# Identity products in TensorE's gaps around the turns of a four-layer sequence kernel, and one layer's embedding products moved into the layer before

**Trace summary.** One profiled execution on the slowest core, in us unless ns is written; L12 is line 12 of the kernel. 1 busy time (PEld: TensorE's weight loads), 2 busy tenths in 40 slices (PEclk: granted clock), 3 DMA queues, 4 the chain that ended last, 5 costly groups with the idle time before them and its releaser, 6 DMA issues.

```text
span 269.2 us, 5349 instructions; the slowest of 8 cores (265.3 to 269.2 us)
## 1 busy us (share of the span) xinstructions
PE 223.9 (83%) x1842; PEld 173.2 (64%) x1842; DVE 184.3 (68%) x319; ACT 131.3 (49%) x218; POOL 115.3 (43%) x120
## 2 busy tenths in 40 slices
PE   7599769886969896889879898849886996898984
PEld 7486657654645455578859743439765975777863
DVE  1476765487973136449787293379987996999962
ACT  2343432645025864154432365697739638576510
POOL 4560021320000002113021160679999997999940
PEclk9899968999998999879999999797999799799999
DMA  5999987000000000000000000695000000000002
GB/s 142 298 269 282 297 306 232 17 0 1 2 0 2 0 2 0 0 2 1 2 0 1 0 2 5 148 290 189 1 2 2 1 2 0 4 0 2 2 0 78
DMA packets 9145, 17.42 MB, mean 65 GB/s; under 512 B 1744, under 2 KB 3792, under 8 KB 9120
## 3 DMA queue, kind: packets, MB, share of 16 engines
q1 hardware_dynamic: 8448, 17.01, 21.6%
q10 hardware_dynamic: 672, 0.09, 0.3%
HBM read 16.54 MB, written 0.56 MB: 64 GB/s over the span
## 4 chain that ended last, share of the span: by engine, by line
PE 47%; DVE 20%; issue 11%; ACT 10%; POOL 6%; DMA 2%; DVEq 2%; ACTq 0%; SPq 0%; POOLq 0%
PE psum L365 6%; PE psum L1372 6%; PE psum L491 5%; DVE store_linear L1600 4%; PE psum L1308 4%; DVE store_scores L906 4%; PE psum L1356 4%; POOL store_emb_w L1295 3%; ACT store_w L1549 3%; PE psum L372 3%; PE psum L1405 3%; PE psum L359 2%; DMA x_rows<-given_x 2%; PE psum L480 2%; ACT store_emb_w L679 2%
## 5 line engine op out<-in xcount | busy, mean ns | idle before, releaser
L1600 DVE TENSOR_TENSOR_SCAN store_linear<-store_w,psum 128x512 f32<-128x512 f32 x60 | 68.3, 1200 | 9.5 <-ACT store_w L1549 8.9
L1295 POOL TENSOR_TENSOR store_emb_w<-store_linear,store_scores 128x1024 f32<-128x1024 f32 x30 | 70.0, 2361 | 3.8 <-DVE store_linear L1600 3.3
L742 POOL TENSOR_TENSOR rstd<-mean_var,eps 128x2 f32<-128x2 f32 x14 | 2.8, 198 | 105.7 <-DVE mean_var L709 105.7
L1549 ACT ACTIVATE store_w<-store_emb_w,decay_rate 128x510 f32<-128x510 f32 x64 | 43.4, 714 | 9.6 <-DVE store_linear L1600 9.6
L1372 PE MATMUL psum<-ident,store_emb_w 128*128 128x128 f32 x240 | 34.0, 291 | 1.7 <-POOL store_emb_w L1295 1.7
L1372 PEld LDWEIGHTS psum<-ident,store_emb_w 128*128 128x128 f32 x240 | 28.8, 150 | 4.5 <-issue 2.5
L1356 PE MATMUL psum<-store_w,store_emb_w 32*128 32x128 f32 (+1 forms) x384 | 20.4, 303 | 8.3 <-DVE store_linear L1600 7.4
L1356 PEld LDWEIGHTS psum<-store_w,store_emb_w 32*128 32x128 f32 (+1 forms) x384 | 17.4, 203 | 12.5 <-issue 12.3
L491 PE MATMUL psum<-store_scores 32*128 32x256 f32 x256 | 19.3, 416 | 5.1 <-DVE store_scores L906 2.0
L365 PE MATMUL psum<-store_w,store_feats 128*128 128x256 f32 x96 | 22.5, 393 | 0.0
L679 ACT ACTIVATE store_emb_w<-psum 128x1024 f32<-128x1024 f32 x12 | 11.9, 1022 | 18.1 <-PE psum L491 18.1
(11 more groups left out here) (177 smaller groups left out, 392.5 us busy)
## 6 DMA issues: line engine op xcount, KB each, us to landing
store_scores<-c_rows SPq DMA_DIRECT2D x8, 512.0 KB, 10.7
store_emb_w<-given_emb_w SPq DMA_DIRECT2D x3, 1024.0 KB, 17.7
store_emb_w<-given_emb_w SPq DMA_DIRECT2D x1, 1536.0 KB, 20.1
store_w<-given_w SPq DMA_DIRECT2D x2, 512.0 KB, 8.9
in_w<-given_in_proj SPq DMA_DIRECT2D x1, 1024.0 KB, 14.7
store_w<-given_w SPq DMA_DIRECT2D x1, 1024.0 KB, 11.0
row_vectors<-given_rows SPq DMA_DIRECT2D x2, 384.0 KB, 11.1
x_rows<-given_x SPq DMA_DIRECT2D x2, 256.0 KB, 4.8
```

Of the source, the lines that this page charges most:

```text
L1295: pool.tensor_tensor(seen[q % NS][:], state[q % NH][:], c_pair(q), ALU.mult)\
L1549: act.activation(by_element(decay[s % ND][:])[:, :, 1:T], by_element(dt[m % 2][:])[:, :, 1:T], ACT.Exp, scale=keep.decay_rate[:, m * N + S ...
L1600: dve.tensor_tensor_scan(state[s // 2 % NH][:, n % 2, :], decay[s % ND][:], inflow_view(s), 0.0, ALU.mult, ALU.add).then_inc(state_ready, 1)
```

**Timings so far.**

| quantity | value |
|---|---|
| device time, three runs | 273.13 us median (270.74 to 285.69) |
| profiled execution: its device time | 270.73 us |
| profiled execution: span of the slowest core (core 3) | 269.2 us |
| spans of the eight cores | 265.3 to 269.2 us |
| mean granted TensorE clock, by core | 0.936 to 0.949 of full speed |
| TensorE busy (share of the span) | 223.9 us (83%) |
| VectorE, ScalarE, GpSimd busy | 184.3, 131.3, 115.3 us |
| chain of waits, by engine | TensorE 47%, VectorE 20%, issue 11%, ScalarE 10%, GpSimd 6% |
| granted clock on core 3, 12 to 14 us | 0.50 |
| granted clock on core 3, 35 to 37, 37 to 39, 40 to 42 us | 0.55, 0.50, 0.50 |
| granted clock on core 3, 106.5 to 108, 108 to 110 us | 0.63, 0.50 |
| granted clock on core 3, 118 to 120 us | 0.50 |
| granted clock on core 3, 168 to 172 us | 0.57 |
| granted clock, 166 to 173 us, cores 0, 1, 5, 6 | 1.00 each |
| granted clock, 166 to 173 us, cores 2, 3, 4, 7 | 0.76 each |

**Task.**

```
for l in (0, 1, 2):
    xn = layernorm(x)
    q, k, v = xn @ Wq, xn @ Wk, xn @ Wv          # + biases, masks
    y = attention(q, k, v)                       # linear (l = 0, 2) or softmax (l = 1)
    scale, shift = split(silu(emb) @ W_emb + b_emb)
    h = layernorm(y) * (1 + scale) + shift
    x = x + silu(h) @ W_out + b_out
shift, scale, gate = split(silu(emb) @ ada_w + ada_b)
xn = layernorm(x) * (1 + scale) + shift
u, z = silu(conv(xn @ in_x)), xn @ in_z
dt_r, B, C = split(u @ x_proj)
y = scan(softplus(dt_r @ dt_w), A, B, C, u) * silu(z)
x = x + gate * (y @ out_proj)
```

**Modification.**

`stay_warm` calls are added, moved and resized. Ahead of layer 0's first turn there are 18 products in place of 12. In `tensor_begin` of layers 0 and 2 three products stand between the two lanes' turns. In `tensor_end` of layer 0, 12 products stand ahead of the first turn and 3 between the turns, in place of 4 behind the second; layer 2 keeps its 5 behind. In layer 1's end the 8 products ahead of the turns become `embed_rows(2)` and 6 products, 3 come between the turns, and 7 at the very end; ScalarE's `copy_rows(2)` moves ahead of `scalar_end(1)` to match. In layer 3 three products stand between `project_dbl` and `project_dt(0)`. Nothing that is computed for the output changes.

```diff
@@ -401,10 +401,14 @@
             last = pe.matmul(gate_ps[:, b, :], pick_wide[:, b, :], emb_rows[3][:, 2 * D:3 * D], start=True, stop=True)
         last.then_inc(gate_done, 1)
 
+    BETWEEN_TURNS = {0: bank_b[0], 2: bank_a[1]}
+
     def tensor_begin(pe, l):
         for p in LANES:
             wait(pe, x_normed[p], l)
             turn_rows(pe, by_feat(upper(bank_a[0])) if l == 3 and p == 1 else by_feat(bank_a[p]), rows[p], x_turned[p])
+            if l in BETWEEN_TURNS and p == 0:
+                stay_warm(pe, upper(BETWEEN_TURNS[l]), ident, 3)
 
     def turn_normed_y(pe, l, p):
         wait(pe, y_normed[p], l)
@@ -415,9 +419,14 @@
         project_rows(pe, h_out[l][p], feats[p], w_vo[:, :, 1, :] if l == 1 else w[l][:, :, OUT, :], out_done[p])
 
     def tensor_end(pe, l):
-        for p in LANES:
-            turn_normed_y(pe, l, p)
-        stay_warm(pe, upper(bank_a[1]), ident, 4 if l == 0 else 5)
+        if l == 0:
+            stay_warm(pe, upper(bank_a[1]), ident, 12)
+        turn_normed_y(pe, l, 0)
+        if l == 0:
+            stay_warm(pe, upper(bank_a[1]), ident, 3)
+        turn_normed_y(pe, l, 1)
+        if l == 2:
+            stay_warm(pe, upper(bank_a[1]), ident, 5)
         for p in LANES:
             project_h(pe, l, p)
 
@@ -593,13 +602,16 @@
         turn_heads(pe, 1, 0)
         wait(pe, yh_ready[1], 0)
         turn_heads(pe, 1, 1)
-        stay_warm(pe, upper(bank_b[0]), ident, 8)
-        for p in LANES:
-            turn_normed_y(pe, l, p)
+        wait(pe, y_ready[0], l)
+        embed_rows(pe, 2)
+        stay_warm(pe, upper(bank_b[0]), ident, 6)
+        turn_normed_y(pe, l, 0)
+        stay_warm(pe, upper(bank_b[0]), ident, 3)
+        turn_normed_y(pe, l, 1)
         for p in LANES:
             project_h(pe, l, p)
-        embed_rows(pe, 2)
         embed_columns(pe, 2)
+        stay_warm(pe, upper(bank_a[1]), ident, 7)
 
 
     def scalar_begin(act, l):
@@ -1042,7 +1054,7 @@
 
     def tensor_program(pe):
         pe.wait_ge(ident_made, 1)
-        stay_warm(pe, upper(bank_b[0]), ident, 12)
+        stay_warm(pe, upper(bank_b[0]), ident, 18)
         tensor_begin(pe, 0)
         pe.wait_ge(w0_in[0], 16)
         tensor_linear(pe, 0)
@@ -1076,8 +1088,8 @@
         prepare_keys(act, 0)
         scalar_begin(act, 1)
         scalar_softmax(act)
+        copy_rows(act, 2)
         scalar_end(act, 1)
-        copy_rows(act, 2)
         scalar_begin(act, 2)
         scalar_linear(act, 2)
         copy_rows(act, 3)
@@ -1419,6 +1431,7 @@
             project_in(z_bank[m], MT + m, z_done)
         for m in range(MT):
             project_dbl(m)
+        stay_warm(pe, bank(3), ident, 3)
         pe.wait_ge(bc_copied, 1)
         project_dt(0)
         turn_b()
```

**After the run.** New time over old: 1.034, so slower.

The changed kernel took 280.72 us (median of four executions, 279.85 to 285.73); the kernel before took 271.94 us in the same comparison (270.36 to 285.69). The ratio is 1.034 with an interval of 1.021 to 1.048: slower. Ratios are taken from the fast executions alone, in which neither group of four neighbouring cores (0 to 3, 4 to 7) was clearly slower than the other; 280.97 and 280.46 us count as such, although both groups held slow cores.

The account below looks back on a forecast made before the run. TensorE, on the chain of waits at half clock, was taken as the bound where the change acts. Gains over layers 0 to 3 summed to 9.5 us, cut by a third to 6.5 of about 271 us: 264.5 us, range 260 to 269 us.

Parts of the forecast that it names:

- TensorE is on the chain of waits and runs at half clock where the change acts: Layers 0 to 3: projections cost 4.71 to 5.40 us there, against 3.62 us at full speed.
- One product costs about 0.24 us at full clock; twelve fit into the idle 3.79 us ahead of layer 0's closing turns: Layer 0's end: twelve identity products take 2.9 us in the gap; three take 0.7 us, about fitting between two turns.
- layer 0's end as a whole: End of layer 0: gains of 1.1 us, 0.5 us of turn, and up to 1.3 us from four products taken out.
- A sum of 9.5 us, of which a third is taken off: Whole kernel: gains on core 3 over layers 0 to 3 sum to 9.5 us, reduced to 6.5 us of about 271 us.
- 1.5 us at the begin of layer 0: Layer 0's begin: gain on core 3 if the clock holds, with the projection there costing 5.12 us against 3.62 us.
- If the clock holds: Condition for all gains on core 3: identity products fill the gaps and TensorE stays at full clock; sum 9.5 us.
- The strongest other way: Layer 0: clock doesn't rise, 18 and 12 products overrun the rows by 0.5 and 2 us; 272 us, no separate chance.
- slower by over 2%: Whole kernel: outcome given chance 0.03, beside 0.66 for faster by over 2% and 0.31 for within 2%.

**Why the prediction was wrong.**

The main cause of the measured 1.034: in all four executions of the changed kernel two to four pairs of neighbouring cores ran at a third granted clock, 0.8125 (1.95 GHz). In the traced one it lasted on four cores from about 16 to 175 us; these ended at 277.4 to 279.4 us, and the others at 257.1 to 265.6 us. In the other three the low mean clocks of the cores (0.805 to 0.879) show it. Of the four executions of the kernel before, one (270.74 us) was traced and is free of it. That 270.36 and 273.13 us were free of it too, and that the fourth, 285.69 us, had it, is inferred: this kernel took 283.49 us or more in every later execution in which a pair had it, and at most 272.97 us in the others. So a kernel held at 0.8125 was compared with one that mostly wasn't, and which executions were met was luck as far as any run shows.

Compared on like terms the changed kernel is quicker. With no core at 0.8125 it took 265.87 us (a single execution) against 271.44 us (median of three), 5.6 us less. Where both had it in every execution, it took 279.37 against 285.78 us on one chip, 6.4 us less, with a ratio of 0.982 (0.976 to 0.988), and 278.79 against 285.92 us on another, 7.1 us less, with a ratio of 0.974 (0.972 to 0.976). The kernel before, traced on that last chip, shows the same low clock on all eight cores.

Point by point:

- "TensorE is on the chain of waits and runs at half clock where the change acts": right for the clock, and for the chain everywhere but in layer 0's begin (fourth point). With no core at 0.8125, all of the five projections that had taken 4.7 to 5.4 us took 3.69 or 3.70 us. Timeline of the changed kernel on core 3 in that execution:

```profile
10.29 3.69 PE L372 MATMUL psum<-store_feats,store_w 128*128 128x256 f32 x16
...
18.62 3.69 PE L365 MATMUL psum<-store_w,store_feats 128*128 128x256 f32 x16 [1.19 <-DMA store_w<-given_w]
...
34.40 2.92 PE L147 MATMUL psum<-ident 128*128 128x128 f32 x24
37.79 0.63 PE L359 MATMUL psum<-ident,rows 128*128 128x128 f32 x4 [0.47 <-DVE rows L727]
...
39.92 3.69 PE L365 MATMUL psum<-store_w,store_feats 128*128 128x256 f32 x16
...
104.95 3.69 PE L365 MATMUL psum<-store_w_vo,store_feats 128*128 128x256 f32 x16
...
113.44 3.69 PE L372 MATMUL psum<-store_feats,store_w 128*128 128x256 f32 x16
...
163.63 3.70 PE L1320 MATMUL psum<-store_w_vo,in_w 128*128 128x512 f32 x8
```

- "One product costs about 0.24 us at full clock; twelve fit into the idle 3.79 us ahead of layer 0's closing turns": right. Twelve took 2.92 us and the turn still waited 0.47 us for VectorE's rows. At 0.8125 they took 3.47 us and ended as the rows came. Up to 2.9 us was forecast for layer 0's end as a whole. With that part alone put back the kernel took 282.09 us against 278.50 us (median of the three executions at 0.8125 on the same chip), 3.6 us; the price may be a little high, as 17 of 24 pairs were at 0.8125 in the one and 5 of 12 in the other.
- "A sum of 9.5 us, of which a third is taken off": the total came out near it on like terms (5.6 to 7.1 us; a third off 9.5 us is 6.3 us, where the forecast said 6.5 us). The parts are told by start times in the timelines, with no core at 0.8125, in medians over the eight cores. The way from the first turn to layer 0's closing turn went from 27.9 to 24.4 us, layer 0's close from 13.9 to 11.4, layer 1's close from 12.0 to 10.4, layer 2 from 34.7 to 33.1, and layer 3 up to the first scan from 24.6 to 23.8. Layer 1's softmax part stayed at 53.9 us, and the rest from the first scan on, for which nothing was forecast, grew from 92.5 to 93.4.
- "1.5 us at the begin of layer 0": the clock did what was forecast (3.69 in place of 5.12 us), but the kernel's time didn't follow. With those products left out (12 ahead of the first turn, none between the turns) it took 264.65 and 266.48 us against 265.87 us, and 279.77 against 279.37 us where both were held at 0.8125. Here the forecast had the wait wrong for the core that ends last. There VectorE stood idle for the transfers of the mask and the biases until 16.99 us, 4.4 us later than on the same core before. Timelines of VectorE on core 3, kernel before, then changed kernel:

```profile
12.62 1.34 DVE L815 TENSOR_SCALAR mask_bias<-key_mask 128x256 f32<-128x256 f32 x2 [1.72 <-POOL block_mask L1013]
...
16.99 2.14 DVE L827 TENSOR_SCALAR mask_bias<-key_mask 128x256 f32<-128x256 f32 x2 [7.33 <-DMA row_vectors<-given_rows]
```

  Where this operation starts late, layer 0's closing turn comes some 20 us after it in both kernels: 19.8 and 19.9 us on the two cores before that started it at 17.1 us, 20.1 and 20.8 us on the two after that started it at 16.7 and 17.0 us, core 3 being one (37.79 us against 35.59 us before). Where it starts early the gain shows: 23.0 to 23.8 us before, on the three cores with a start at 11.6 to 12.6 us, and 20.8 to 21.4 us after, on the three with one at 11.0 to 11.5 us. So the term came on cores whose data land early, and not on the one that sets the time. (One traced execution of each, on different chips or at different times.) Core 3's span fell by 4.9 us (269.2 to 264.3), the median of the cores' spans by 7.9 us (267.7 to 259.8).
- "If the clock holds", with half clock as its only other level: this is the step that failed. The sum has no term for a third level, and on the chip on which the changed kernel ran with it and without it, it costs about 13 us (278.5 against 265.9 us), some twice what the change saves. The strongest other way was put at 272 us, by the 18 and 12 products staying at half clock; with no core at 0.8125 they took 5.66 and 2.92 us on core 3, where half clock throughout would be 8.6 and 5.8 us. The forecast had in front of it an execution of 285.69 us, 4.6% above the next of three. It started from 271 us all the same and gave "slower by over 2%" a chance of 0.03, although such executions can turn the verdict by how many of them either kernel meets.

The Trainium skill, "TensorE: Matmul & The Clock Gate", Part 1, describes a peak-current limiter that takes a whole die to 13/16 of the clock once three of its cores run dense matmuls, and holds it while the load lasts. The level agrees: 13/16 is the 0.8125 of the records. The extent doesn't: here it came on pairs, and one pair alone ran at it while the other three never did (cores 6 and 7 at mean clocks of 0.854 and 0.855, the others at 0.937 to 0.955, in the kernel before with the 18 products ahead of and the 3 between layer 0's first turns), so the measurement decides that a pair can be held by itself. How it ends doesn't look like the end of a load either: on 36 of the 38 cores traced with it, it lasted 157 to 162 us, whether it had begun at 15 to 23 us or at 42 to 44 us of the span, so that it ended at two different places of the program, ahead of layer 3's scan and well within it.

What stays open: whether the change makes the low clock likelier. In the first comparison it came in four of four executions after and, as inferred above, in one of four before. On two later chips it came to every execution of both kernels, and there the changed kernel had it on 45 of 56 pairs of cores against 96 of 112. On another chip, the one that showed both, the two variants with the fuller start (18 products ahead of layer 0's first turn and 3 between its turns) had it more often, in 12 of 12 executions, than the kernel before, in 4 of 7; the changed kernel, which has the fuller start too, had it in 3 of 4, and without the fuller start in 2 of 4. These counts are small. The fuller start goes with an earlier beginning, 15.3 to 19.3 us (or 42.5 to 44.3 us) in place of 19.5 to 23.2 us in the two traced executions without it that show the low clock. How the chip chooses the pairs no run shows.

**What to carry to other kernels.**

Read the spans and the mean clock of every core, of every execution, before a ratio is believed: here two groups of cores 12 to 22 us apart in one execution meant a clock, not a kernel. Where the times of one kernel already spread by 5%, compare only executions whose cores had the same clock, and make them on more than one chip. Identity products that spare TensorE the half clock paid here at either level (5.6 us with no core at 0.8125, 6.4 and 7.1 us with it), so an idle gap ahead of a turn is worth trying to fill, as long as the products end before the rows arrive. They gained nothing where the last core waited for a transfer, in layer 0's begin.

**What the runs showed of the hardware that was not expected.**

- A third granted clock, 0.8125, on pairs of neighbouring cores. On core 3 of the changed kernel it lasted from 15.4 to 174.4 us but for three short stretches at 0.50; with layer 0's end put back it came back on core 0 after an idle gap of 3.36 us and 6.8 us at 0.50. On the chip that showed executions with it and without it, it costs both kernels about 13 us (284.5 against 271.4 us before, 278.5 against 265.9 us changed).
- It begins at several moments: 15.3 to 23.2 us or 42.5 to 44.3 us, on the two cores of a pair within 0.3 us of each other, each counted from its span's start. It ends at 174 to 182 us or, on some cores, at 201 to 205 us. Its length hardly varies: 157 to 162 us on 36 of 38 cores, short stretches at 0.50 included, and 185 us on the other two (cores 4 and 5 of the kernel before). What sets the length no run shows.
- How often it comes differs: the kernel before had it in 4 of 7 executions on one chip, in 11 of 11 and 17 of 17 on two others. As each chip was met at another time, chip and time aren't told apart.
- Some executions go lower still. The kernel before showed mean clocks of 0.78 to 0.80 on four cores and took 293.19 us; on another chip it took 293.89 us with four cores at 0.78 and 296.23 us with four at 0.785 to 0.809. The changed kernel's slowest execution, 285.73 us in the first comparison, had cores 0 and 1 at 0.815 and 0.805. No trace shows what level that was.
